# Value products of a head group in one go, and the fillers between score pairs dealt out anew

### What does this kernel compute?

```python
def _L0_attn_ref(x, Wq, bq, Wk, bk, Wv, bv, Wo, bo, rel_emb):
    ...
    sim = jnp.einsum('bhid,bhjd->bhij', q, k)
    rp_bucket = _rel_pos_bucket_causal(n)
    bias = rel_emb[rp_bucket]
    sim = sim + jnp.transpose(bias, (2, 0, 1)) * SCALE
    ...
    attn = jax.nn.softmax(sim, axis=-1)
    out = jnp.einsum('bhij,bhjd->bhid', attn, v)
    out = out.transpose(0, 2, 1, 3).reshape(b, n, d)
    return out @ Wo.T + bo
...
    xn = _layernorm(x, axis=-1)
    x = x + _L0_attn_ref(xn, ...) + _L0_ffn_ref(xn, ...)
```

### What does the change do?

The value products of a group are now issued in one call, with both portions one after the other, behind the first pair of scores two groups later. The down products move to other places in the order; for the last tile there is one behind the first pair of each of groups 0 to 6. The count of matmuls is the same.

```diff
-            def weigh_values(grp, kt):
-
+            def weigh_values(grp):
                 b, g = divmod(grp, 4)
-                if kt == 0:
-                    pr.fill(PV)
-                    pe.wait_ge(probs_ready, probs_n.step(2))
-                for r in range(4):
-                    h, p = 4 * r + g, probs[:, (4 * grp + r) % P_SLOTS, :]
-                    mm = nc.tensor.matmul(PV.ps[32 * r:32 * r + 32, kt * P:256],
-                                          v_one[:, 2 * (1 - b) + 1 - kt, h * (HD + 1):h * (HD + 1) + 32],
-                                          p[:, 256 * kt:256 + 128 * kt],
-                                          start=(kt == 0), stop=(kt == 1), tile_position=(0, 32 * r))
-                if kt == 1:
-                    mm.then_inc(PV.full, 1)
-                    freed["heads", grp] = pr.released(PV)
+                pr.fill(PV)
+                pe.wait_ge(probs_ready, probs_n.step(2))
+                for kt in range(2):
+                    for r in range(4):
+                        h, p = 4 * r + g, probs[:, (4 * grp + r) % P_SLOTS, :]
+                        mm = nc.tensor.matmul(PV.ps[32 * r:32 * r + 32, kt * P:256],
+                                              v_one[:, 2 * (1 - b) + 1 - kt, h * (HD + 1):h * (HD + 1) + 32],
+                                              p[:, 256 * kt:256 + 128 * kt],
+                                              start=(kt == 0), stop=(kt == 1), tile_position=(0, 32 * r))
+                mm.then_inc(PV.full, 1)
+                freed["heads", grp] = pr.released(PV)
...
                     for u in first:
                         prob_scores(*u)
                     if grp >= 2:
-                        weigh_values(grp - 2, 1)
-                    if grp in (0, 1, 3, 4):
+                        weigh_values(grp - 2)
+                    if grp in (range(7) if last else (0, 1, 5, 6)):
                         down(next(late))
...
                     for u in second:
                         prob_scores(*u)
-                    if grp >= 1:
-                        weigh_values(grp - 1, 0)
-                    if grp == 0:
+                    if grp == 0 or (grp == 3 and not last):
                         down(next(late))
...
-                weigh_values(6, 1)
+                weigh_values(6)
                 if not last:
                     project_v()
-                down(next(late))
-                weigh_values(7, 0)
-                weigh_values(7, 1)
-                down(next(late))
+                    down(next(late))
+                weigh_values(7)
+                if not last:
+                    down(next(late))
                 transpose_heads(2)
-                down(next(late))
                 transpose_attn(0)
                 transpose_heads(3)
```

### What does the profiler show before the change?

How to read it: one execution, slowest core, us unless ns; L and a number is a source line. 1 busy time by engine, 2 the same in 40 slices (tenths; PEclk the granted TensorE clock), 3 DMA queues, 4 the chain that set the end, 5 groups by cost and what they waited for, 6 DMA issues and landing times.

```text
span 635.5 us, 10123 instructions
## 1 busy us (share of the span) xinstructions
PE 592.8 (93%) x3596; PEld 344.0 (54%) x3596; DVE 495.4 (78%) x1050; ACT 461.0 (73%) x709; POOL 224.0 (35%) x189
## 2 busy tenths in 40 slices
PE   4889999999999999899998999989999999989996
PEld 3545556554565556555465555655556555555553
DVE  4899867887688876988859887688768887578872
ACT  3867677877678776886778857787668867778663
POOL 5764323443044411444214432244314443053400
PEclk9999999999999999999999999999999999999999
DMA  6840025100340006100061000610024000520000
GB/s 203 300 167 1 3 63 188 35 2 1 148 136 1 4 1 225 59 1 3 1 233 51 2 3 16 218 51 2 2 96 157 16 2 2 182 86 1 3 2 17
DMA packets 27379, 42.56 MB, mean 67 GB/s; under 512 B 2505, under 2 KB 17921, under 8 KB 25153
## 3 DMA queue, kind: packets, MB, share of 16 engines
q1 hardware_dynamic: 27040, 41.77, 19.0%
q10 hardware_dynamic: 288, 0.16, 0.1%
HBM read 26.82 MB, written 2.25 MB: 46 GB/s over the span
## 4 chain that ended last, share of the span: by engine, by line
PE 78%; ACT 8%; DVE 7%; issue 4%; DMA 1%; SPq 0%; POOL 0%; ACTq 0%; DVEq 0%; POOLq 0%
PE y L426 19%; PE scores L458 8%; PE values_misc L470 8%; PE up L368 6%; PE gate L368 5%; PE up L370 4%; PE up L369 4%; PE scores L442 4%; PE gate L370 3%; PE gate L369 3%; PE values_misc L442 3%; PE values_misc L482 3%; ACT scores L638 2%; ACT u_buf L675 2%; DVE probs L907 2%
## 5 line engine op out<-in xcount | busy, mean ns | idle before, releaser
L1081 POOL TENSOR_TENSOR aw_buf<-s_buf,comb_all 128x512 f32<-128x512 f32 x128 | 167.8, 1311 | 273.0 <-DVE s_buf L893 165.8
L907 DVE TENSOR_TENSOR probs<-scores,bias 128x384 f32<-128x384 f32 x256 | 133.9, 551 | 41.8 <-PE scores L459 38.8
L426 PE MATMUL y<-aw_buf,dn_t 128*128 128x512 f32 x256 | 139.8, 628 | 0.0
L693 ACT ACTIVATE probs<-probs 128x768 f32<-128x768 f32 x128 | 106.0, 846 | 46.3 <-DVE probs L907 44.8
L669 ACT ACTIVATE s_buf<-gate,gate_bias 128x512 f32<-128x512 f32 x128 | 88.0, 687 | 31.9 <-PE gate L370 29.9
L675 ACT ACTIVATE u_buf<-up,up_bias 128x512 f32<-128x512 f32 x128 | 88.1, 688 | 29.3 <-PE up L370 28.1
L893 DVE SCALAR_TENSOR_TENSOR s_buf<-s_buf,u_buf 128x512 f32<-128x512 f32 x128 | 105.8, 827 | 2.6
L888 DVE TENSOR_SCALAR u_buf<-u_buf 128x512 f32<-128x512 f32 x128 | 74.5, 582 | 14.9 <-ACT u_buf L675 14.9
L368 PE MATMUL gate<-xn_hi,gu_lo 128*128 128x512 f32 x128 | 77.5, 605 | 5.2 <-ACT s_buf L669 3.6
L458 PEld LDWEIGHTS scores<-q_rows,k_rows 32*128 32x128 f32 x256 | 32.6, 181 | 66.5 <-issue 38.1
L458 PE MATMUL scores<-q_rows,k_rows 32*128 32x256 f32 x256 | 64.3, 380 | 3.6 <-DVE probs L907 1.6
(11 more groups left out here) (112 smaller groups left out, 817.0 us busy)
## 6 DMA issues: line engine op xcount, KB each, us to landing
comb_all<-comb_dram SPq DMA_DIRECT2D x16, 1024.0 KB, 6.3
q_rows<-qk_hi SPq DMA_DIRECT2D x16, 256.0 KB, 4.6
k_rows<-qk_hi SPq DMA_DIRECT2D x16, 256.0 KB, 4.6
x_in<-in_x SPq DMA_DIRECT2D x8, 256.0 KB, 3.3
probs<-in_gu_t SPq DMA_DIRECT2D x8, 256.0 KB, 4.7
bias<-dist_dram SPq DMA_DIRECT2D x4, 512.0 KB, 5.9
q_rows<-qk_lo SPq DMA_DIRECT2D x8, 256.0 KB, 4.6
k_rows<-qk_lo SPq DMA_DIRECT2D x8, 256.0 KB, 4.3
```

What stands on the lines that cost most here:

```text
L426: nc.tensor.matmul(Y.ps[:], dn_t[:, k, :], aw_buf[:, k % AW_SLOTS, :], start=False, stop=False).then_inc(slot_free, 1)
L693: nc.scalar.activation(p, p, ACT.Exp).then_inc(probs_ready, 1)
L907: nc.vector.tensor_tensor(probs[:, u % P_SLOTS, :], s.ps[:, 0:384], bias[:, h, :], ALU.add).then_inc(s.free, 1)
L1081: nc.gpsimd.tensor_tensor(aw_buf[:, k % AW_SLOTS, :], s_buf[:, k % SU_SLOTS, :], comb_all[:, k // 2, :], ALU.mult).then_inc(weighted, 1)
```

### How fast was the old version?

| | |
|---|---|
| time, median of 2 runs | 639.27 us (637.47 to 641.08) |
| profiled execution | 637.88 us, span 635.5 us |
| TensorE matmul (PE) busy | 592.8 us, 93% of the span |
| VectorE (DVE) busy | 495.4 us, 78% |
| ScalarE (ACT) busy | 461.0 us, 73% |
| GpSimd (POOL) busy | 224.0 us, 35% |
| granted TensorE clock | 0.999 |

### What did the forecast say?

The prediction took TensorE to bound the attention stage: 639 - 6 (merged value products) - 3 (idle time) + 1 (down product from the tail), about 631 us, 8 times in 10 between 623 and 640.

### What happened to the run time?

Run time went up by 3.6%.

The changed kernel took 661.7 us (median of 11 runs, 659.88 to 666.66), the kernel before 638.95 us (median of 10). The ratio is 1.036, 95% interval 1.032 to 1.041: slower. The profiled execution took 659.95 us with a span of 658.2 us, 22.7 us longer than the span of before.

A forecast was written before the change was run, and what follows sets the result against it.

The forecast's parts named there:

- TensorE bounds the stage, since it is busy 24.78 of 25.59 us: Attention stage: TensorE, busy 24.78 of 25.59 us, is the bound; VectorE, busy 19.62 us, comes near only locally.
- Merging saves 0.13 us in each of six groups, 6 us in all, on TensorE's path: Value products of six split groups: joining them saves 0.8 us per tile, 6 us over 8 tiles, on TensorE's path.
- The wait for the routing weights is covered by the down product ahead of it, worth 3 us: Attention stage: perhaps half of TensorE's 0.81 us of idle time goes, saving 3 us in seven tiles.
- The down product taken from the tail costs 1 us in all: Tail to attention stage: the move saves little in the tail and costs its time in the stage, 1 us lost.
- The strongest way to the other side: second pairs with little behind them stall for VectorE, 648 us: Groups 4 to 6: 0.6 us stalls, 17 us in seven tiles, less 8 saved: 648 us; over 2% slower 0.06.

### Why was the prediction wrong?

It forecast 631 us, 1% faster, with TensorE as the bound of the whole attention stage. The kernel took 661.7 us against 638.95 us, a ratio of 1.036.

The main cause is where the expert down products stand. In the first part of the stage, up to the first scores of the sixth of the eight groups (group 5), the queues of ScalarE and VectorE allow hardly an earlier end than the kernel before had, so taking a down product out of it gains almost nothing. The kernel before had five down products in that part and none in the rest of the stage. The change left four there and put two behind it; one of the two came from the first part, the other from the tail behind the stage, where only 0.2 us came back. The first part took 17.40 us before and 17.04 us after, although one down product and one portion of value products had left it and the value products were merged. With the down products moved and the value products left in two portions it took 17.74 us. The rest of the stage took 8.19 us without a down product and 10.85 us with two, of about 1.06 us each. There most of the chain of waits lies on TensorE (VectorE's pieces, 401.35 to 402.64 and 405.38 to 405.94, are 1.9 of the 10.85 us). Moving just one of the two from group 6 back to group 4 left the first part at 17.03 us, took 1.06 us off the rest, and brought the kernel to 650.37 us; with all down products back at their places and the value products still merged it took 647.93 us.

Step by step:

- *TensorE bounds the stage, since it is busy 24.78 of 25.59 us.* This is the step that failed. Being busy was not the same as being the limit: the order before had down products where TensorE would otherwise have waited. With VectorE's additions cut to half their columns and TensorE's instructions untouched, the stage of the kernel before fell from 25.59 to 24.21 us. In the changed kernel the chain of waits leaves TensorE for 6 us in the stage that was read (392.27 to 398.22) for ScalarE's copies of q and k, the router's exponential behind them, and VectorE's kept weights and additions. With the router's exponential issued earlier the stage fell by 0.55 us. The Trainium skill, page "TensorE: Matmul & The Clock Gate", section "Architectural detail: the array is 16× 32×32, not 1× 128×128", says that the queues of ScalarE and VectorE are strictly first in, first out. The trace agrees: VectorE stood idle 1.36 us ahead of the kept weights (L857) while a score bank was full and waiting. It waited there for 1.02 us in the kernel before too, but TensorE spent most of that time on a down product (384.98 to 386.03). The two rows of VectorE, before and after:

```profile
386.44 0.19 DVE L862 SCALAR_TENSOR_TENSOR kept<-rank,exps 128x32 f32<-128x32 f32 x1 [1.02 <-ACT exps L654]
396.95 0.19 DVE L857 SCALAR_TENSOR_TENSOR kept<-rank,exps 128x32 f32<-128x32 f32 x1 [1.36 <-ACT exps L649]
```

- *Merging saves 0.13 us in each of six groups, 6 us in all, on TensorE's path.* The saving in TensorE's stream was real (0.78 us merged against 0.57 + 0.35), but it was not on the path. The merge takes the value products away from the second pair of every group; where nothing else long stands there, that leaves gaps of 1.09 us, which is two additions of 0.55 us. With the merge alone the stage was 0.67 us longer, not 0.8 us shorter, and the kernel took 647.93 us.
- *The wait for the routing weights is covered by the down product ahead of it, worth 3 us.* It was covered: TensorE's 0.55 us of idle time ahead of the transposes of these weights (L408) is gone. But the down product that covers it cost 0.96 us itself (399.38 to 400.34), and another wait of 0.67 us arose in front of it (397.66); in all, TensorE's idle time in the stage rose from 0.81 to 1.53 us. The row of the kernel before:

```profile
389.22 0.60 PE L408 MATMUL misc<-ident,combine 128*8 128x128 f32 x4 [0.55 <-DVE combine L874]
```

- *The down product taken from the tail costs 1 us in all.* That the tail gives little back was right: 0.2 us per tile. The cost in the stage was mis-sized: at about 1.06 us for a down product, even one per tile with nearly nothing back from the tail makes 7 us in seven tiles, not 1. And not one but two stood behind the first scores of group 5, 2.1 us per tile and about 15 us in seven tiles. In the last tile three went from the tail into the stage: its stage grew by 4.03 us and its tail shrank by 0.79 us.
- *The strongest way to the other side: second pairs with little behind them stall for VectorE, 648 us.* This did happen. Cutting VectorE's addition from 551 to 351 ns took the difference between the two stages from 2.30 to 1.48 us, so the addition carries 0.8 us per tile, a third of the 2.30 us, and half of that ahead of group 5. It was not the largest part.
- *The clock was left out.* In the profiled execution of the changed kernel TensorE's granted clock fell to its lower level, 1.2 GHz, in three stretches within its stages, and each of those stages took about 1.5 us longer: 4.5 of the 22.7 us. The profiled execution of the kernel before has no such stretch in its stages, though other executions of it ran at granted clocks down to 0.975. That the clock has these two levels is also what the Trainium skill says, page "TensorE: Matmul & The Clock Gate", section "What's actually happening"; the trace agrees with 0.50 and 0.51 granted. With the one down product moved back, or with the router's exponential earlier, the clock did not fall in the first seven tiles. What makes it fall stays open: once TensorE had idled 0.96 us shortly before, but in the sixth tile it had been busy 6.74 of the 6.76 us before (458.74 to 465.50).

How the 2.3 us per tile divide between the moved down products, the short gaps and the router's chain can't be settled to a tenth: alone the merge cost 0.67 us, the new places of the down products 1.16 us, and together 2.30 us.

### What carries over to other kernels?

An engine that is 97% busy in a stage may be busy with fillers put where it would have waited: before moving one, ask for each place what the next instruction behind it waits for. If it is another engine's queue, the filler can be free there (here one more down product ahead of group 5 cost nothing); if it is the filler's own engine, it costs its full duration (here 1.06 us). With only two score banks, keep the gaps between pairs even (one down product behind the other pair of a group was worth 0.6 us) and none shorter than the two additions that must empty the banks. Joining small matmuls saves time only if what they leave behind does not become such a short gap.

### What did the runs show of the hardware?

VectorE's addition of a score bank and a bias table took 551 ns for 384 columns and 351 ns for 192, so 200 ns for 192 columns and a fixed 151 ns. The Trainium skill, page "VectorE: DVE Perf Modes", section on the TRN2 errata, gives (N + 151)/0.96 ns for a float32 addition of N columns, which makes an estimate of 557 and 357 ns; both measurements lie 6 ns below.

A down product cost, from start to start, 1.06 us between score or value products on both sides (403.84 to 404.90 in the changed kernel), 0.96 us between value products and transposes of 128 rows (399.38 to 400.34), 0.95 us between such transposes and scores (379.67 to 380.62), and 0.86 us between two transposes (626.15 to 627.01 in the kernel before). So what stands on either side of a product changes what it costs.

With the router's exponential issued earlier, VectorE's step for the kept weights lasted 1.09 us, where it takes 0.19 us in the changed kernel. In each of seven tiles it began while GpSimd made two subtractions and ended 0.05 us behind them. That GpSimd held it fits this, but no run shows it by itself.
